# PSUM banks of the attention turn: two for scores and three for row maxima, in place of three and two

### Which function is being tuned?

```python
xn = layer_norm(x, norm_w, norm_b)
q = (xn @ q_w + q_b).reshape(Bx, Tx, H, -1)
k = (xn @ k_w + k_b).reshape(Bx, Tx, H, -1)
att = jnp.einsum('bnhl,bmhl->bnmh', q, k)
att = att + (1.0 - mask) * -1000000.0
att = jax.nn.softmax(att, axis=2)
v = ((xn @ v_w + v_b) * src_mask[:, :, None]).reshape(Bx, Tx, H, -1)
y = jnp.einsum('bnmh,bmhl->bnhl', att, v).reshape(Bx, Tx, Dx)
h = layer_norm(y, sb_norm_w, sb_norm_b) * (1.0 + scale) + shift
h = jax.nn.silu(h) @ out_w + out_b
return x + h
```

### Which lines change?

The bank of score u goes from u mod 3 to u mod 2, and that of maximum i from i mod 2 to i mod 3. TensorE's waits for a free bank follow. The other banks stay, and so do all instructions and their order. The warm-up matmul of the first turn writes bank 1 in place of bank 2.

```diff
         SCORES = 0
-        MAXIMA = 3
+        MAXIMA = 2
         OUTPUT = 5
...
-                nc.scalar.activation(probs[:, s % PROBS, hh, :], ps[:, SCORES + u % 3, :], ACT.Exp
+                nc.scalar.activation(probs[:, s % PROBS, hh, :], ps[:, SCORES + u % 2, :], ACT.Exp
...
-                nc.vector.tensor_reduce(row_max[:, g, n, m:m + 1], ps[:, MAXIMA + i % 2, :], AX.X, ALU.max
+                nc.vector.tensor_reduce(row_max[:, g, n, m:m + 1], ps[:, MAXIMA + i % 3, :], AX.X, ALU.max
...
-                if i >= 2:
-                    pe.wait_ge(a_read.sem, a_read.at(b, i - 1))
+                if i >= 3:
+                    pe.wait_ge(a_read.sem, a_read.at(b, i - 2))
                 elif not first(b):
-                    pe.wait_ge(a_read.sem, a_read.at(b - 1, STEPS * HG + i - 1))
-                mm(ps[:, MAXIMA + i % 2, :], q_stack[0:K_MAX, h, n * P:(n + 1) * P], k_stack[0:K_MAX, h, :],
+
+                    last_in_bank = max(v for v in range(STEPS * HG) if v % 3 == i)
+                    pe.wait_ge(a_read.sem, a_read.at(b - 1, last_in_bank + 1))
+                mm(ps[:, MAXIMA + i % 3, :], q_stack[0:K_MAX, h, n * P:(n + 1) * P], k_stack[0:K_MAX, h, :],
...
-                if u >= 3:
-                    pe.wait_ge(probs_ready.sem, probs_ready.at(b, u - 2))
+                if u >= 2:
+                    pe.wait_ge(probs_ready.sem, probs_ready.at(b, u - 1))
                 elif not first(b):
 
-                    last_in_bank = max(v for v in range(STEPS * HG) if v % 3 == u)
+                    last_in_bank = max(v for v in range(STEPS * HG) if v % 2 == u)
                     pe.wait_ge(probs_ready.sem, probs_ready.at(b - 1, last_in_bank + 1))
-                mm(ps[:, SCORES + u % 3, :], k_stack[0:K_EXP, g * HG + hh, m * P:(m + 1) * P], q_stack[0:K_EXP, g * HG + hh, :],
+                mm(ps[:, SCORES + u % 2, :], k_stack[0:K_EXP, g * HG + hh, m * P:(m + 1) * P], q_stack[0:K_EXP, g * HG + hh, :],
...
-                                keep_warm(1, 2)
+                                keep_warm(1, 1)
```

### What did one profiled run look like?

The page is one execution under the profiler, slowest core; times in us unless marked ns, Lnnn a source line. Parts: engine busy times, 40 slices in busy tenths (PEclk is TensorE's granted clock), DMA queues, the critical chain, the costliest instruction groups (busy, mean ns, idle before and its releaser), DMA issues.

```text
span 415.9 us, 6494 instructions
## 1 busy us (share of the span) xinstructions
PE 387.6 (93%) x1944; PEld 177.8 (43%) x1944; DVE 323.6 (78%) x694; ACT 244.1 (59%) x431; POOL 89.6 (22%) x82
## 2 busy tenths in 40 slices
PE   7998989898987999999999999989999998899996
PEld 3455574654743334354333344423335432232434
DVE  3668979797669978977988978788897787986133
ACT  1251634425621477966587895568797567678633
POOL 1884031140417003430001460000243000100010
PEclk9999999999999999999999999999999999999999
DMA  7930000000337502482020473320248212000101
GB/s 224 369 121 26 25 0 25 2 0 1 128 102 227 156 2 76 133 251 80 1 78 2 135 239 87 127 79 1 76 119 262 78 51 78 1 2 1 53 0 50
DMA packets 25768, 36.08 MB, mean 87 GB/s; under 512 B 2120, under 2 KB 21000, under 8 KB 25744
## 3 DMA queue, kind: packets, MB, share of 16 engines
q1 hardware_dynamic: 25744, 35.79, 27.5%
HBM read 20.96 MB, written 14.69 MB: 86 GB/s over the span
## 4 chain that ended last, share of the span: by engine, by line
PE 67%; DVE 16%; ACT 5%; DMA 4%; issue 3%; POOL 3%; SPq 1%; DVEq 0%; ACTq 0%; POOLq 0%
PE ps L1367 14%; PE ps L1195 12%; PE ps L1351 11%; PE ps L1322 11%; DVE row_max L990 7%; PE ps L1181 6%; PE ps L1189 3%; PE ps L1166 2%; DMA k_stack<-mask_scratch 2%; PE ps L1381 2%; DVE stats L808 2%; PE ps L1174 1%; POOL qk_rest L508 1%; POOL qk_part L511 1%; PE ps L1131 1%
## 5 line engine op out<-in xcount | busy, mean ns | idle before, releaser
L990 DVE TENSOR_REDUCE row_max<-ps 128x1 f32<-128x512 f32 x256 | 167.0, 685 | 37.9 <-PE ps L1322 36.8
L682 ACT ACTIVATE probs<-ps 128x512 f32<-128x512 f32 x256 | 143.7, 597 | 62.1 <-PE ps L1351 61.4
L1322 PE MATMUL ps<-k_stack,q_stack 99*128 99x512 bf16 x256 | 97.9, 382 | 8.8 <-DVE row_max L990 5.5
L1351 PE MATMUL ps<-q_stack,k_stack 101*128 101x512 bf16 x256 | 96.3, 382 | 3.6 <-ACT probs L682 3.6
L1367 PE MATMUL ps<-probs,v 128*32 128x512 f32 x512 | 70.6, 605 | 0.0
L1351 PEld LDWEIGHTS ps<-q_stack,k_stack 101*128 101x128 bf16 x256 | 24.5, 97 | 63.7 <-ACT probs L682 43.2
L1322 PEld LDWEIGHTS ps<-k_stack,q_stack 99*128 99x128 bf16 x256 | 24.9, 97 | 59.0 <-DVE row_max L990 38.5
L487 POOL TENSOR_TENSOR var_eps<-mean_var,eps_col 128x4 f32<-128x4 f32 x12 | 2.4, 199 | 151.6 <-DVE mean_var L815 151.6
L1195 PE MATMUL ps<-w_out,tanh_h 128*128 128x256 f32 x128 | 31.1, 380 | 0.2
L1131 PE MATMUL ps<-zeros 128*128 128x512 bf16 x88 | 27.7, 413 | 1.2 <-DVE zeros L777 1.2
L1195 PE MATMUL ps<-w_qv,xn_t 128*128 128x512 f32 x64 | 28.8, 592 | 0.0
(11 more groups left out here) (119 smaller groups left out, 497.6 us busy)
## 6 DMA issues: line engine op xcount, KB each, us to landing
scratch<-qk_part SPq DMA_DIRECT2D x16, 384.0 KB, 3.3
q_stack<-scratch SPq DMA_DIRECT2D x16, 384.0 KB
k_stack<-scratch SPq DMA_DIRECT2D x16, 384.0 KB
scratch<-qk_part SPq DMA_DIRECT2D x16, 256.0 KB, 2.8
scratch<-qk_part SPq DMA_DIRECT2D x16, 128.0 KB, 2.1
x<-in_x SPq DMA_DIRECT2D x1, 1536.0 KB, 13.1
out<-x SPq DMA_DIRECT2D x3, 512.0 KB, 3.0
mask_wide<-in_mask_BxSx_fk SPq DMA_DIRECT2D x4, 256.0 KB, 3.1
```

Source lines behind the costliest of these rows:

```text
L682: nc.scalar.activation(probs[:, s % PROBS, hh, :], ps[:, SCORES + u % 3, :], ACT.Exp).then_inc(probs_ready.sem, 1)
L990: nc.vector.tensor_reduce(row_max[:, g, n, m:m + 1], ps[:, MAXIMA + i % 2, :], AX.X, ALU.max).then_inc(a_read.sem, 1)
L1322: mm(ps[:, MAXIMA + i % 2, :], q_stack[0:K_MAX, h, n * P:(n + 1) * P], k_stack[0:K_MAX, h, :], start=True, stop=True).then_inc(a_ps.sem, 1)
L1351: mm(ps[:, SCORES + u % 3, :], k_stack[0:K_EXP, g * HG + hh, m * P:(m + 1) * P], q_stack[0:K_EXP, g * HG + hh, :], start=True, stop=True). ...
```

### What were the times without the change?

| | |
|---|---|
| median of 3 runs | 421.04 us (418.39 to 422.37) |
| profiled execution, its own time | 417.68 us |
| profiled execution, span | 415.9 us |
| TensorE busy | 387.6 us (93%) |
| VectorE busy | 323.6 us (78%) |
| ScalarE busy | 244.1 us (59%) |
| GpSimd busy | 89.6 us (22%) |
| granted TensorE clock | 1.00 of full speed |

### What happened to the run time?

The edit cost 1.1% of the run time.

The kernel became slower: a median of 424.31 us (422.67 to 427.27, 8 runs) against 419.58 us (418.39 to 422.37, 8 runs), a ratio of 1.0114 with a 95% interval of 1.0072 to 1.0157. The profiled execution took 423.26 us (before 417.68 us), its span is 421.5 us (before 415.9 us). The 421.04 us that stand ahead of the prediction are the median of three of the eight runs of the kernel before.

A forecast was written before the change was run, and what follows sets the result against it. The chain of waits was taken as mostly TensorE (67%), with VectorE the tighter reader. A gain of 4.5 us less 1.2 us lost was put at net 3 us: 421.0 - 3 = 418.0 us, between 410 and 428.

The forecast's parts named there:

- 4.5 gained: Three full turns: stalls of TensorE for row_max removed, 9 us at most, of which half stays, 4.5 us.
- 1.2 lost: Last turn, maxima done, scores alone feeding ScalarE: one bank less leaves about 0.2 us in each of six steps, 1.2 us.
- the tighter reader: Attention turns, 180 us: VectorE 116.4 us on maxima, 26.3 idle before them; ScalarE 99.6 us on exponentials, 42.7 idle.
- 88 ns a tile: Scores and maxima without other matmuls between: the two-bank reader holding TensorE becomes ScalarE (597 ns), no longer VectorE (685 ns).
- six VectorE bursts: Statistics, splitting of maxima, v_sum, SiLU: some six a turn over three full turns, about 0.5 us gained for each.
- the stall that the prediction chose as its example: At 256.80 TensorE idle 0.37 us for row_max, after VectorE starved 0.61 us at 252.33; such stalls were to be removed.
- the score wait: After a removed row_max stall the sequencer next meets a wait for a score bank, so half of 9 us stays.
- The counter-argument: ScalarE's long extras with two banks: 0.3 us lost in about 30 steps, 9 us; 428 us; slower by over 1% 0.30.

### Why was the prediction wrong?

The prediction was 418.0 us, a gain of 3 us (4.5 gained less 1.2 lost, 3.3, rounded); measured were 424.31 us against 419.58 us. The time lay in the range of 410 to 428 us, the direction was wrong. Below, interval sN runs from the weighing of the values issued in step N of a turn to the next one; there are three full turns of 16 steps and a last one without work for a next batch.

**The main cause.** Two score banks are too few for ScalarE, the reader of the scores. With the scores cut from three banks to two and the maxima left at two, the kernel took 424.07 us against 419.28 us, all of the loss; the attention turns, from first to last weighing of values, took 256.84 us where they had taken 252.12. Most of it sits where a cast or a tanh of over 1 us stands between two exponentials. With the 1.04 us cast of step 7 shortened in the changed kernel, the interval there fell from 4.05 to 3.34 us (3.37 before the change) and the turns by 2.14 us; with the 1.06 us tanh of step 8 shortened, the interval fell from 5.56 to 5.02 us and the turns by 2.43 us, while shortening the same tanh in the kernel before left 5.13 us as it was and took 0.19 us off the turns. The rest is mostly in the last turn, in steps with nothing long between exponentials: three intervals of 2.39 to 2.55 us grew to 2.88 or 2.89 us, 1.31 us together.

**The step that failed: the full turns were charged nothing for the lost score bank.** The prediction called VectorE "the tighter reader" by busy and idle sums, then took ScalarE as the slower reader with two banks, "shorter by 685 - 597 = 88 ns a tile", and so put the only cost, 1.2 us, on the last turn. Compared without the seams told of below, the lost score bank cost 6.52 us: 4.14 us in the three full turns, 2.38 us in the last. By sums and means the trade looks good, and it stays good in the profile after: those of both readers barely moved. But what a bank is worth depends on the place: on how many tiles TensorE would write, at that place, before the reader is back. In step 7 three scores go out around a cast of 1.04 us, and taking the third bank away cost 0.67 us; around a cast of 1.05 us in s4, where a projection follows, two go out, and it cost nothing. Nor does the longest single absence decide it. VectorE has the longest, one instruction of 2.04 us in s4, and only two maxima stand unread there: a third bank for them gave nothing (5.00 us with either number).

**The size of the gain.** It was put at 0.5 us for each of six VectorE bursts in each of three full turns, half of it lasting, 4.5 us. The third maxima bank without its seam measured 2.01 us (256.84 us with two and two banks, 254.83 us with three maxima banks and the seam softened), and the seam took 2.30 us away again (257.13 us as the change stands). Only 1.06 us of the 2.01 lie in the full turns, under a quarter of the 4.5; the other 0.95 us lie in the last turn, where no gain was forecast. In the second full turn the gains are 0.1 us each in s1, s2 and s5 and 0.2 us in s13, and s6 grew by 0.1 us. The mechanism is there: the waits of weight loads for row maxima fell from 76 to 13. But the stall that the prediction chose as its example, at 256.80 us, gave nothing back: its interval s10 is 3.75 us before, and 3.76 us with three maxima banks and the seam softened. At that place TensorE's weight load then waits 0.53 us for an exponential, the score wait that the prediction had expected to eat half.

**What was overlooked: the seam.** The diff shows it in the lines that look for the last tile in a bank, and the trace of the kernel before had one on the scores, with TensorE idle for 0.91 us. With 64 tiles a batch and three banks, the last and the next first lie in one bank. The change moved this seam from the scores, where softening it in the kernel before saves 1.80 us of the turns, to the maxima, where softening it saves 2.30 us. The move costs 0.5 us in net.

The sum of the turns by these runs: taking the score bank without any seam 256.84 - 250.32 = +6.52 us; the scores' seam gone -1.80; the third maxima bank -2.01; the maxima's seam +2.30; together +5.01 us, which is 257.13 - 252.12.

**The last turn.** The prediction put 1.2 us on the steps where scores alone feed ScalarE. The seven intervals from s9 to s15 of the last turn sum to 20.39 us before and 21.56 us with the change, +1.17 us. That the number fits is luck in part. It was to be 0.2 us in each of six steps; three intervals grew by 0.34 to 0.49 us (2.88 or 2.89 us for 2.39 to 2.55 us), s15 shrank by 0.15 us, and s10 and s11 moved by +0.62 and -0.61 us. And s8 of that turn, with its tanh, grew by another 0.87 us (3.76 to 4.63), which was not in the sum.

**The counter-argument was the better argument.** The sentence on the other side named ScalarE's "long extras (casts, tanh, copies)" and the waits before the scores that were already there. It had the mechanism right, and the spread wrong: not 0.3 us in each of 30 steps, 9 us, but 6.52 us, of which 0.1 to 0.7 us in three steps of a full turn (s6, s7, s8), 0.25 us in s14 of two of them, and over a third in the last turn. Slower by over 1% was given 30%.

**Not the clock.** The changed kernel's profiled execution had a granted clock of 0.991 and the one before 1.00, but that belongs to other stretches: 20 to 40 and 120 to 140 us, where the kernel before stood at 1.00. The windows 20 to 40, 120 to 140 and 140 to 400 us of the changed kernel (busy us by engine, then the granted clock, DMA share and GB/s):

```profile
20.00:40.00 20.00, 17.55 (x104) 12.23 (x104) 16.83 (x39) 7.39 (x12) 11.70 (x12) 0.91 0.27 81
120.00:140.00 20.00, 16.63 (x66) 7.47 (x65) 16.86 (x33) 3.92 (x6) 9.10 (x8) 0.91 0.58 165
140.00:400.00 260.00, 247.50 (x1326) 98.58 (x1328) 208.55 (x413) 188.54 (x337) 39.08 (x28) 1.00 0.27 84
```

From 140 us on, where 5.01 us were lost, the clock stood at 1.00, the 2.4 GHz level, in both kernels. Executions of the kernel before beside the experiments had mean clocks of 0.983 to 0.999 too. The Trainium skill, in TensorE: Matmul & The Clock Gate, section "A second HAM failure mode: psum-queue depth-cycling", tells of a kernel whose cycling through PSUM banks left idle gaps that made the clock go up and down. By that account more waits in a shorter rotation could cost clock as well; this trace does not bear it out: the gaps are there, up to 1.2 us long, and the stretch stands at 1.00.

Not followed to its end: the runs show which bank two smaller shifts belong to, and not which instruction makes them. Interval s6 grew by 0.10 us with the score bank taken and by another 0.10 us with the third maxima bank. Interval s14 grew by 0.25 us in two turns with the score bank taken (3.51 to 3.76 us), and fell by 0.23 us in the first with the third maxima bank (3.99 to 3.76 us).

### What carries over to other kernels?

When buffers are dealt between two readers of one in-order engine, do not go by their busy shares or mean times, and not by the longest absence of each alone: go to each place where a reader is away and count the tiles that the writer sends before the reader is back. In the two places counted here TensorE had to wait where they were more than the banks, and not where they were not. In the trace of the kernel before this count is three scores around the cast of step 7 and two around the equal cast of s4, and the runs charged 0.67 us and nothing for the third score bank. That count was made at these places alone; no run tested it as a rule for a whole kernel. Look as well at the stretches where one reader is fed alone: in the last turn three such intervals lost 1.31 us with nothing long between the readings. The Trainium skill, Perfetto Trace Analysis, section "Matmuls", asks that independent matmul groups rotate through different banks so that reading out overlaps the next matmuls; the traces here agree, and show besides that the length of each rotation counts: one bank taken from the scores cost 4.7 us. Check every rotation at the point where a loop starts again: where the tile count is not a multiple of the number of banks, the first tile may lie in the bank of the last, and dealing the last tile to another bank gave back 1.8 and 2.3 us of the turns here at no cost that the traces show.

### What did the runs show of the hardware?

Placed relative to each other, the steps of the turns repeat within some 0.02 us between traces, chips and kernels where an edit does not touch them: s8 of the second turn was 5.56, 5.57, 5.56 and 5.57 us in four kernels with two score banks and the whole tanh. The part before the turns does not: the first weighing came between 146.38 and 149.04 us in eight traces, and in the three kernels that shorten a tanh or a cast behind it, it came 1.7 to 2.1 us later than in the kernels they were made from. A difference of 2 us in a change to one stage is therefore read better from that stage's own intervals than from the kernel's time.
